# The order of four-matmul passes around two group sums on TensorE

### Which function is being tuned?

```python
xg = x.reshape(b, 8, c // 8, n)
mean, var = xg.mean(axis=(2, 3), keepdims=True), xg.var(axis=(2, 3), keepdims=True)
xn = ((xg - mean) * rsqrt(var + 1e-5)).reshape(b, c, n) * gamma[:, None] + beta[:, None]
q, k, v = (einsum('oc,bcn->bon', w, xn) + bias[:, None] for w, bias in ((wq, bq), (wk, bk), (wv, bv)))
attn = softmax(einsum('bci,bcj->bij', q, k) * c ** -0.5, axis=-1)
out = einsum('bcj,bij->bci', v, attn)
return x + einsum('oc,bcn->bon', wp, out) + bp[:, None]
```

### Which lines change?

The loop over the first two chunks of N is written out, and in the second chunk low pass 1 stands ahead of the mean sums and low pass 2 ahead of the variance sums. No operand, wait or other engine's program is changed.

```diff
-            for k in range(2):
-                pe.wait_ge(vp_hi_ready, k + 1)
-                weight_pass(n_banks, VP, k, 0)
-                if k == 0:
-                    pe.wait_ge(vp_lo_ready, 1)
-                else:
-                    group_sum(0, 0)
-                    pe.wait_ge(vp_lo_by_pool, 1)
-                weight_pass(n_banks, VP, k, 1)
-                if k == 1:
-                    group_sum(0, 1)
-                weight_pass(n_banks, VP, k, 2)
+            pe.wait_ge(vp_hi_ready, 1)
+            weight_pass(n_banks, VP, 0, 0)
+            pe.wait_ge(vp_lo_ready, 1)
+            weight_pass(n_banks, VP, 0, 1)
+            weight_pass(n_banks, VP, 0, 2)
+            pe.wait_ge(vp_hi_ready, 2)
+            weight_pass(n_banks, VP, 1, 0)
+            pe.wait_ge(vp_lo_by_pool, 1)
+            weight_pass(n_banks, VP, 1, 1)
+            group_sum(0, 0)
+            weight_pass(n_banks, VP, 1, 2)
+            group_sum(0, 1)
```

### Where does the old version spend its time?

One profiled execution on the slowest core, in us unless ns is written; L12 is line 12 of the kernel. 1 busy time (PEld: TensorE's weight loads), 2 busy tenths in 40 slices (PEclk: granted clock), 3 DMA queues, 4 the chain that ended last, 5 costly groups with the idle time before them and its releaser, 6 DMA issues.

```text
span 300.1 us, 3403 instructions; the slowest of 8 cores (296.9 to 300.1 us)
## 1 busy us (share of the span) xinstructions
PE 293.1 (98%) x1289; PEld 242.0 (81%) x1289; DVE 214.3 (71%) x413; ACT 109.1 (36%) x165; POOL 4.7 (2%) x8
## 2 busy tenths in 40 slices
PE   8988999999999999999999999999999999999995
PEld 6766888888888888888888888888888888888885
DVE  3497969997689999997897423122899899972132
ACT  2544923122159554615600122222396257300000
POOL 0031000000000000001000000000000000000000
PEclk9995999999999999999999999999999999999999
DMA  7996613083000000005502610000000000036441
GB/s 190 306 334 223 154 35 126 2 230 119 0 3 0 1 2 0 0 0 146 136 1 76 171 35 0 0 2 0 0 0 2 1 0 3 0 92 135 112 82 70
DMA packets 9232, 20.93 MB, mean 70 GB/s; under 512 B 1024, under 2 KB 1280, under 8 KB 9216
## 3 DMA queue, kind: packets, MB, share of 16 engines
q1 hardware_dynamic: 9216, 20.72, 25.1%
HBM read 16.52 MB, written 4.19 MB: 69 GB/s over the span
## 4 chain that ended last, share of the span: by engine, by line
PE 91%; DMA 4%; DVE 3%; SPq 1%; ACT 0%; issue 0%; DVEq 0%
PE bank L360 29%; PE bank L395 27%; PE bank L371 15%; PE bank L329 15%; DMA aux<-w_vp 4%; PE bank L274 3%; PE bank L381 2%; DVE stats L543 2%; SPq L155 1%; DVE at_lo L518 0%; DVE m_lo L518 0%; ACT at_hi L418 0%; PE bank L270 0%; DVE mean_var L545 0%; DVE aux L762 0%
## 5 line engine op out<-in xcount | busy, mean ns | idle before, releaser
L360 PE MATMUL bank<-xn_hi,yz_hi 128*128 128x512 f32 x128 | 49.8, 389 | 0.0
L360 PE MATMUL bank<-xn_lo,yz_hi 128*128 128x512 f32 x128 | 49.8, 389 | 0.0
L360 PE MATMUL bank<-xn_hi,yz_lo 128*128 128x512 f32 x128 | 49.8, 389 | 0.0
L395 PE MATMUL bank<-at_hi,yz_hi 128*128 128x512 f32 x120 | 46.9, 391 | 0.0
L395 PE MATMUL bank<-at_lo,yz_hi 128*128 128x512 f32 x120 | 46.7, 389 | 0.0
L395 PE MATMUL bank<-at_hi,yz_lo 128*128 128x512 f32 x120 | 46.7, 389 | 0.0
L458 ACT ACTIVATE score<-bank,r_col 128x512 f32<-128x512 f32 x32 | 21.7, 686 | 37.6 <-PE bank L360 25.9
L518 DVE TENSOR_TENSOR at_lo<-score,at_hi 128x512 fp32r<-128x512 f32 (+1 forms) x37 | 28.1, 763 | 5.5 <-ACT at_hi L414 5.2
L463 ACT ACTIVATE score<-score 128x512 f32<-128x512 f32 x32 | 20.1, 627 | 25.5 <-DVE score L737 25.5
L476 ACT ACTIVATE yz_hi<-bank,u_col 128x512 fp32r<-128x512 f32 x16 | 11.0, 691 | 48.8 <-PE bank L329 48.8
L714 DVE TENSOR_TENSOR bank<-score,bank 128x512 f32<-128x512 f32 x24 | 16.7, 694 | 16.3 <-ACT score L458 15.8
(11 more groups left out here) (90 smaller groups left out, 431.2 us busy)
## 6 DMA issues: line engine op xcount, KB each, us to landing
x_in<-x SPq DMA_DIRECT2D x8, 512.0 KB, 10.5
aux<-x SPq DMA_DIRECT2D x16, 256.0 KB, 4.3
out<-aux SPq DMA_DIRECT2D x15, 256.0 KB, 3.1
score<-w_qk SPq DMA_DIRECT2D x4, 512.0 KB, 7.1
aux<-w_vp SPq DMA_DIRECT2D x3, 512.0 KB, 13.1
score<-wq_t SPq DMA_DIRECT2D x1, 1024.0 KB, 12.5
score<-wk_t SPq DMA_DIRECT2D x1, 1024.0 KB, 7.5
score<-wp SPq DMA_DIRECT2D x1, 1024.0 KB, 6.8
```

Source lines behind the costliest of these rows:

```text
L360: last = pe.matmul(acc(first + S0 + n)[:, :], l, r, start=(k == 0 and m == 0), stop=(k == CT - 1 and m == 2))
L395: last = pe.matmul(acc(first + V0 + n)[:, :], l, r, start=(k == 0 and m == 0), stop=(k == NT - 1 and m == 2))
```

### How fast was the old version?

| what | value |
|---|---|
| time, median of 3 executions | 301.39 us (301.35 to 321.0) |
| profiled execution, its own time | 301.87 us |
| span of its slowest core (core 4), first to last instruction | 300.1 us |
| spans of the 8 cores | 296.9 to 300.1 us |
| mean granted TensorE clock, die 0 and die 1 | 0.999 and 0.991 |
| TensorE matmul busy, core 4 | 293.1 us (98%) |
| VectorE, ScalarE, GpSimd busy | 214.3, 109.1, 4.7 us |
| all waits of TensorE on core 4 | 1.5 us at the start, 0.2 us for a low part, 2.1 us for the channel statistics (L545) |
| Y's first 96 matmuls (L329) in the chain of waits | 21.76 us, 0.227 us each |

### Did it help?

The edit saved 0.68% of the run time.

The changed kernel takes 299.48 us (median of 7 executions, 298.91 to 299.71) against 301.35 us for the kernel before, measured beside it. The ratio is 0.9932 with a 95% interval of 0.9908 to 0.9955: 1.4 to 2.8 us faster. The profiled execution took 299.0 us; the span of its slowest core is 297.2 us. A few executions of several kernels here took over 320 us, with cores granted 0.82 to 0.91 of the full clock on average; they are in no count and no mean of spans.

The account below looks back on a forecast made before the run. TensorE was taken to bound the kernel. Y would start 3.3 us earlier on core 4 (at most 0.9 us filled hole, the rest clock), but core 3 limits the gain to 1.5 us: 301.39 becomes 299.9 us, range 298.7 to 301.3.

Parts of the forecast that it names:

- Step 1: Ahead of the mean sums, four matmuls (0.9 us) go into TensorE's 2.10 us wait, leaving pauses of 0.3 and about 0.8 us.
- Step 2: Behind the mean sums, VectorE limits the gain: its variance step moves 0.8 us earlier, from 26.40 to 25.6.
- Step 3: Behind the wait on core 4, the clock's fall to 0.50 vanishes in most executions; all but 0.9 of 3.3 us.
- Step 4: Slowest core's span goes from 300.1 to about 298.6 us, a 1.5 us gain, limited by core 3 with late statistics.
- The step from the span to the time: The 1.5 us gained on the slowest core's span comes off the measured time: 301.39 becomes 299.9 us.
- The lead survives to the end: Behind Y no wait of TensorE is listed, so the 3.3 us by which Y starts earlier is kept.
- The other side: Later, scattered idle makes the clock fall on cores that had kept it, costing core 3 3 us; time about 302.9 us.

### Why the prediction came out right, and which reason in it was wrong

**The main cause.** The gain comes from TensorE's clock. In the kernel before, TensorE idled 1.2 to 2.5 us ahead of the mean sums; this idle is called the hole. On four of the eight cores of its profile the granted clock fell right behind the hole (0.50 on core 4 from 24 to 30 us). Over 24 executions 102 of 192 cores had a mean granted clock of at most 0.994 (they are called fallen) and took 298.56 us on average, against 296.69 us for the cores at the full clock. With the change 1 of 56 fell, and cores at the full clock took 296.65 us, as before. The kernel's time is that of its slowest core, and in each of 42 executions of the kernel before the slowest core was a fallen one (299.48 us on average, against 297.54 us with the change). Six matmuls of no use put into the hole of the old order, with no useful work moved, gave 299.91 us against 301.24, with 2 of 72 fallen: most of the gain. The prediction said 299.9 us, 1.5 us down, mostly by the clock; measured were 299.48 us and 1.9 us.

This agrees with the Trainium skill, "TensorE: Matmul & The Clock Gate", Part 1, by which the engine has two levels, 1.2 and 2.4 GHz, and "the default state is throttled, and activity releases the throttle"; the rows here show the two levels as a granted 0.50 and 1.00. On core 4 of the kernel before the granted clock was 0.50 between 24 and 30 us, 0.92 between 30 and 34 and 1.00 behind that, with TensorE busy all the time, so the release under work shows too.

**Step 1, four matmuls fit into the hole: right in sum, wrong in its split.** The engine was expected to pause 0.3 us for GpSimd's operand and 0.8 us for the statistics. On the slowest core it paused 1.26 us for GpSimd and hardly at all for the statistics: the weights had arrived later there (GpSimd's operation began at 20.59 us, not at 19.53). On the eight cores of that execution the pause for GpSimd was 0.51 to 1.33 us, and one core alone waited for the statistics, 0.37 us.

**Step 2, VectorE limits what is gained behind it: right, but 0.8 us of it were put down to the order.** Y was forecast 7.8 us behind the mean sums and came 7.70 us behind them. At the full clock it had come 7.9 us behind them already, so moving 0.9 us of TensorE's work gave 0.2 us. The prediction let VectorE's variance step come 0.8 us earlier because the variance sums could start earlier. On a core at the full clock that step came 1.64 us behind the mean sums before the change and comes 1.63 us behind them now: the 0.8 us are the clock's as well. The chain of waits of the changed kernel runs through VectorE there, not through TensorE (core 4: start us, us, what; left out are the steps between):

```profile
24.24 0.33 PE bank L270 x2
...
25.95 0.60 DVE m_lo L518
26.55 0.55 DVE at_lo L518
...
28.19 0.55 DVE x_in L571
28.73 1.15 DVE at_lo L518
29.88 0.04 issue
29.92 2.12 PE bank L274 x8
```

With the changed kernel and one eviction moved in VectorE's order alone, Y came 0.49 us later behind the mean sums, as much as VectorE's last low part did (0.48 us).

**Step 3, the clock no longer falls: right, but not for the reason it gave.** The prediction named it as the weak step and based it on the idle being "spread as 0.3 and 0.8 us". Spreading is not what helps. By its own figures the sum of the idle went down too, from 2.10 to 1.1 us, and the runs go with that. With low pass 1 moved but the variance sums left right behind the mean sums, TensorE idled in pieces of at most about 1.3 us, 2.04 us together on one core, and the kernel took 301.5 us with 29 of 80 core executions fallen. Filling 0.7 us of that with three matmuls of no use, and leaving the longest piece, gave 299.67 us and 2 of 88. The falls went with how much idle there was in all around the sums. In the profiled executions of all seven kernels, 17 of the 56 cores had 1.8 us or more between the high pass and the variance sums, and 8 of them fell behind the sums; of the 5 with 1.33 to 1.72 us one fell, and of the 34 with less none fell there. (One of the 34 had fallen between 8 and 12 us, behind a wait of 1.94 us that ended at 7.37 us.) The change needs both of its halves because the second one fills the 0.8 us that TensorE would otherwise wait for VectorE between the two sums. The second half alone, low pass 2 ahead of the variance sums and the mean sums where they were, leaves the hole (31 of 80 fell) and delays the variance sums by 0.9 us; it took 300.81 us.

**Step 4, the slowest core goes to 298.6 us: mis-sized, and partly offset by a second error.** It was read from one core that kept the full clock and still took 298.6 us because its statistics were complete only at 25.4 us. That lateness was taken for a property of the core (core 3). It is one draw: at the full clock this core took 296.4 us on average over 42 executions of the kernel before, and 295.6 us in the profile of the changed one. In the changed kernel the slowest core of an execution took 297.1 to 297.9 us, and 297.7 us in the one of the median time, so the term was 0.9 us too high.

The step from the span to the time erred the other way. An execution's time is 1.7 to 1.9 us above the span of its slowest core in every execution on record (301.87 and 300.1 us, 299.0 and 297.2 us), so 298.6 us of span would be a time of 300.4 us. The prediction took the 1.5 us that lie between 300.1 and 298.6 off 301.39, the median of other executions, though the 300.1 us belong to one that took 301.87 us. That made the forecast 0.5 us too low. That 299.9 us came within 0.4 us of the measured time is in this part luck.

**The lead survives to the end: right.** From Y's first matmul to the end of the span 265.3 us pass on core 4 of both kernels.

**The other side, falls on more cores through scattered idle:** it did not come. That idle in pieces can let the clock fall is real, as the kernel with only low pass 1 moved showed (29 of 80); with both passes moved the idle around the sums was 0.5 to 1.3 us in the profiled execution, and 1 of 56 fell.

Open is how the clock decides on one core and not on another with the same idle, and whether idle counts alike wherever it stands. Before the change core 4 fell with a hole of 2.1 us and core 2 of the same execution did not with 2.5 us. With the eviction moved on VectorE, TensorE had a further pause of 0.83 to 0.93 us some 6 us behind the mean sums, on one core 2.15 us together with the first; 1 of 72 fell, and none in the profiled execution.

### What carries over to other kernels?

A wait of one or two microseconds on a matmul-bound core may cost more in the clock behind it than in itself: look at the granted clock of the stretch behind the wait on all cores and over several executions, since the slowest core sets the time and one trace shows one draw. Add up all idle of TensorE near the place, fill it with work that is ready (or, where none is, with matmuls of no use, which gave 0.50% of the 0.68% here), and try a change in two halves: here neither half alone showed a gain clear of the noise (1.0017 and 0.9987 of the time before), and only both together did. When work is moved into a hole, take its worth from a core at the full clock: here another engine's chain left 0.2 us of 0.9.

### What did the hardware show beyond that?

Idle in pieces lets the clock fall: core 0 of the kernel with three dummy matmuls fell with pauses of 1.01 and 0.97 us, with 4 matmuls between them. In the kernel before, a fall cost a core 1.5 to 3.1 us of distance between the mean sums and Y (9.47 to 11.07 against 7.93 us).

With the eviction moved on VectorE, a GpSimd operation on 4 columns took 1.92 us instead of 1.01 us, on all eight cores. On core 0 it started 0.15 us after a VectorE subtraction of two SBUF operands of 1024 columns; it ended 0.86 us behind that subtraction. In the changed kernel it started during an eviction from PSUM and took 1.01 us, although a subtraction of two SBUF operands began 0.44 us behind its start; that subtraction took 1.21 us, as usual. The Trainium skill, "SBUF — State Buffer", "Who interferes with whom", says that a VectorE instruction with two SBUF inputs contends with a GpSimd instruction that reads SBUF; the 1.92 us agree. VectorE then waited 0.98 us for GpSimd's result, and its chain came out 0.48 us longer although an eviction of 0.68 us had been taken out of it.
